# A graph network's first edge pass: GpSimd's gathers of a quad also wait for the factors of two quads back

### What is the reference?

```
Q, K, V = x@Wq+bq, x@Wk+bk, x@Wv+bv          # per node
E       = edge_attr@We+be                    # per edge
score   = exp(clip(sum_12(K[src]*Q[dst]/sqrt(12) * E), -5, 5))
h       = segment_sum(V[src]*score, dst) / (segment_sum(score, dst) + 1e-6)
x       = layernorm(x + h)
```

### Which lines change?

`edge_pass_pool` gets one more argument, `paced`. The first pass gives `q_done` for it: ahead of quad q's four gathers GpSimd now also waits until `q_done` counts q-1, that is until the factors of quad q-2 are made. The other passes give none.

```diff
-        def edge_pass_pool(pool, table, width, freed):
+        def edge_pass_pool(pool, table, width, freed, paced=None):
             for q in range(NQ):
                 k = q % GQ
                 wait(pool, freed, q - GQ + 1)
+                if paced is not None:
+                    wait(pool, paced, q - 1)
                 for j in range(TQ):
                     t = q * TQ + j
                     pool.indirect_dma_start(rows[:, k, j, 0:width], None, table,
...
-            edge_pass_pool(pool, kv_table, KV, msg_done)
+            edge_pass_pool(pool, kv_table, KV, msg_done, paced=q_done)
```

### What did one profiled run look like?

The page is one execution under the profiler, slowest core; times in us unless marked ns, Lnnn a source line. Parts: engine busy times, 40 slices in busy tenths (PEclk is TensorE's granted clock), DMA queues, the critical chain, the costliest instruction groups (busy, mean ns, idle before and its releaser), DMA issues.

```text
span 5355.5 us, 58541 instructions
## 1 busy us (share of the span) xinstructions
PE 2851.2 (53%) x16234; PEld 2421.3 (45%) x16234; DVE 1950.0 (36%) x4524; ACT 1384.0 (26%) x4351; POOL 3203.5 (60%) x3366
## 2 busy tenths in 40 slices
PE   6677777777666666666675553333334333333334
PEld 5555555555556655655563342222324222322224
DVE  4544444444456555555555111111113221111224
ACT  2111111111243333333334331111112121111113
POOL 4555555555526666666665666666665666666665
PEclk6777777777658777777777555555556555555555
DMA  6655555555543333333231111111112111111111
GB/s 189 172 151 150 145 150 149 144 150 143 143 109 83 82 83 83 82 84 82 83 81 40 34 34 35 35 35 35 36 35 45 35 35 35 35 35 35 34 35 45
DMA packets 337344, 431.74 MB, mean 81 GB/s; under 512 B 99312, under 2 KB 248675, under 8 KB 336941
## 3 DMA queue, kind: packets, MB, share of 16 engines
q0 software_dynamic: 133120, 245.58, 18.9%
q1 hardware_dynamic: 203917, 182.42, 12.6%
HBM read 406.71 MB, written 21.00 MB: 80 GB/s over the span
## 4 chain that ended last, share of the span: by engine, by line
another core or an unknown queue 39%; PE 24%; DVE 16%; issue 10%; ACT 5%; POOL 4%; DMA 1%; ACTq 0%; DVEq 0%; SPq 0%
PE bank L642 14%; POOL rows L550 4%; PE bank L655 2%; DVE same L1570 2%; DVE first_only L1266 2%; DVE same L1266 2%; PE bank L657 2%; DVE first_only L1408 2%; DVE prod L1338 2%; DVE score L1340 2%; DVE prod L1336 1%; PE bank L749 1%; PE bank L697 1%; ACT acc L942 1%
## 5 line engine op out<-in xcount | busy, mean ns | idle before, releaser
L642 PE MATMUL bank<-same,rows 128*96 128x128 f32 x4992 | 1055.5, 384 | 1462.5 <-issue 521.0
L642 PEld LDWEIGHTS bank<-same,rows 128*96 128x96 f32 x4992 | 913.1, 245 | 1586.3 <-issue 858.4
L550 POOL DMA_INDIRECT rows<-kv_table,src_idx x832 | 789.4, 949 | 712.4 <-DVE msg L1346 465.0
L550 POOL DMA_INDIRECT rows<-pair_table,src_idx x832 | 786.4, 945 | 525.2 <-issue 209.8
L550 POOL DMA_INDIRECT rows<-h_table,src_idx x832 | 788.8, 948 | 427.8 <-issue 232.0
L942 ACT COPY acc<-bank 96x511 f32 (+1 forms) x832 | 478.5, 575 | 2159.2 <-remote 1614.8
L550 POOL DMA_INDIRECT rows<-ci_table,src_idx x832 | 784.9, 943 | 411.8 <-issue 239.6
L1266 DVE TENSOR_TENSOR same<-bank,rank_col 128x512 f32<-128x512 f32 x624 | 420.9, 678 | 1000.3 <-remote 663.2
L1570 DVE TENSOR_SCALAR same<-iota_s,rank_col,src_hi 128x128 f32<-128x128 f32 x832 | 233.7, 359 | 899.0 <-remote 742.8
L655 PE MATMUL bank<-weights,first_only 97*128 97x96 f32 x1664 | 441.8, 359 | 72.3 <-issue 47.9
L642 PEld LDWEIGHTS bank<-same,msg 128*105 128x105 f32 x1664 | 300.8, 245 | 383.0 <-DVE same L1266 265.9
(11 more groups left out here) (173 smaller groups left out, 3232.7 us busy)
## 6 DMA issues: line engine op xcount, KB each, us to landing
first_only<-q_table SPq DMA_DIRECT2D x832, 72.0 KB
first_only<-in_attr_cols SPq DMA_DIRECT2D x104, 384.0 KB
first_only<-rank_rows SPq DMA_DIRECT2D x104, 256.0 KB
first_only<-keep_rows SPq DMA_DIRECT2D x104, 192.0 KB
rows<-kv_table,src_idx POOLq DMA_INDIRECT x832
rows<-pair_table,src_idx POOLq DMA_INDIRECT x832
rows<-ci_table,src_idx POOLq DMA_INDIRECT x832
rows<-h_table,src_idx POOLq DMA_INDIRECT x832
```

What stands on the lines that cost most here:

```text
L550: pool.indirect_dma_start(rows[:, k, j, 0:width], None, table, bass.IndirectOffsetOnAxis(ap=src_idx[:, t:t + 1], axis=0)).then_inc(rows_in ...
L642: mm = pe.matmul(out[0:nrow, here], left(j), right(j), start=(j == 0), stop=(j == TQ - 1), skip_group_check=True)
```

### What were the times without the change?

| | us |
|---|---|
| median of three runs | 5345.75 |
| the three runs | 5343.43, 5345.75, 5356.19 |
| profiled execution | 5357.31 |
| its span, first to last instruction | 5355.5 |
| mean granted TensorE clock, share of full speed | 0.647 |
| TensorE busy | 2851.2 (53% of the span) |
| GpSimd busy | 3203.5 (60%) |
| VectorE busy | 1950.0 (36%) |
| ScalarE busy | 1384.0 (26%) |

### Faster or slower?

Run time went down by 2.6%.

The changed kernel takes 5212.01 us (median of 8 runs, 5201.49 to 5216.12); the kernel before took 5347.35 us in 8 runs beside it. The ratio is 0.9743, with an interval of 0.973 to 0.9756: 135 us less, where 163 were forecast. The profiled execution took 5209.4 us.

What follows compares the result with a forecast made beforehand. In the first pass, GpSimd's gather runs, which hold TensorE's signals, and the VectorE chain freeing buffers stand in a row. Gains of 144 us steady, 6 at the start and 13 at the ends, together 163, gave 5183 us; range 5045 to 5362.

Steps and rivals of the forecast that it cites:

- Completions held by the runs: First edge pass: a TensorE completion falling into a run of gathers is acted on only after the run; `prod` 5.7 us late.
- VectorE's chain moves beside the run: First pass: the 3.01 + 0.27 us from `prod` to GpSimd's restart would lie beside the next gathers, not ahead of them.
- Runs of four, as each quad needs a signal of its own: First pass: with a run-ahead of two, GpSimd's runs become mostly four gathers, 6.1 us a quad instead of 6.93.
- The waits cost nothing: The 206 added GpSimd waits cost no time as instructions; a run of eight holding one still starts gathers 1.25 us apart.
- The signal's price: Idle time behind a run until TensorE's signal: 1.43 us after four gathers, 6.11 us a quad.
- The larger-gain rival: First pass: pairs stay together, signal 1.1 us after a run, 5.4 us a quad; 295 us less, 5051; chance 0.13.
- The second pass as measure: Second-pass waits bound the signal's price: 1.31 or 1.43 us after four gathers, 2.20 after eight, mean 1.67.
- Start, ends and the total: First pass: 6 us gained at the start, 13 in head and tail, 144 in the steady part; together 163 us.
- Slower: Rival: runs of four with the factors' signal third, 3.09 us behind, 7.77 us a quad; 152 us more, 5498; chance 0.17.
- TensorE as the bound at its slower level: Rival: first pass at TensorE's 1.2 GHz level, 6.5 us a quad; 89 us less, 5257; chance 0.15.
- double-buffering: By this rule, cutting run-ahead from four quads to two would raise or keep the time; 6.36 us said two suffice.

Runs made afterwards that it cites:

- pause: The kernel before with two GpSimd memsets of an unused tile behind every quad's four first-pass gathers, about 1.2 us: ratio 0.9725 to the kernel before.
- half of the rows: The changed kernel with two gathers a quad in place of four, from quad 4 on: ratio 0.8832 to the kernel before.
- no unused matmul: The changed kernel without the wide matmul in every quad whose result nobody uses: ratio 0.9691 to the kernel before.
- one wait: The changed kernel without the wait for `msg` where GpSimd waits for the factors: ratio 0.9647 to the kernel before.
- run-ahead of one quad: The changed kernel with its new wait one quad stricter, for the factors of quad q-1: ratio 0.9774 to the kernel before.

### Why was the prediction right, and where it was not?

**Completions held by the runs: right for the signal that sets the pace, too wide as a rule.** Three experiments bear it out from different sides: gaps in the runs bring the signals (pause), shorter runs bring them sooner (half of the rows), less TensorE work does not (no unused matmul). The Trainium skill's "Perfetto Trace Analysis" (Tensor Engine Instruction) has a matmul's end as an estimate. That leaves the modelled 6.3 us open as a size; but where nothing was held the count lay 0.01 to 0.02 us behind the modelled end, the pause added nothing to TensorE, and `prod` came 1.27 us after the fourth gather, so not the estimate but the run made it late. The prediction had every completion in a run wait for the run's end. In the changed kernel those of the first 2 us did not, and in the kernel before 11 of 66 waits of `prod` ended before the run did, by up to 2 us.

**VectorE's chain moves beside the run: right.** `msg` no longer releases GpSimd; 3.0 + 0.27 us left the pair's cycle.

**Runs of four, as each quad needs a signal of its own: wrong.** This is the first step that failed. Each quad does need its own signal, but the second one of a pair comes early in the run and is not held (403.77, above), so GpSimd does not stop for it and the runs stayed eight long. GpSimd's wait before a run fell to 2.6 us and not to 1.4.

**The waits cost nothing: wrong.** This is the second. I had taken the cost from a wait that was met already, inside a run. Where GpSimd really waits, two waits cost it 0.65 us behind `prod` and one 0.16, once a run.

**The signal's price: right in sum, by luck.** I forecast runs of four with 1.43 us behind them, 6.11 us a quad. What came is 9.72 + 2.01 + 0.65 = 12.38, 6.19 a quad. With one wait the same run would give 9.72 + 2.01 + 0.16 = 11.89, 5.95 a quad, an estimate from these numbers: the longer runs took off what the second wait put on. The larger-gain rival had the pairs right and the signal's 1.1 us wrong. Runs of four at 6.05 us came only with a single wait.

**The second pass as measure: right.** Its 2.20 us behind a run of eight is near the 2.01 of the changed kernel and the 0.16 of a single wait together.

**Start, ends and the total.** 7 us at the start, 6 forecast; about 6 in head and tail, 13 forecast; 135 in the steady part, 144 forecast. (Outside the steady part the pass has 139 gathers, not 127: twelve lie ahead of 60 us.) That makes 148 us between the profiled executions for 163; the medians lie 13 us closer still. That the 5212 measured lies 29 us above the 5183 forecast, as much as one wait saves, is chance.

**The rivals.** Slower needed 2.25 us behind a run of four; the runs of four that occurred had 1.34. TensorE as the bound at its slower level did not come: the clock rose to 0.80 to 0.84, and even at 0.66 the cycle held. The Trainium skill's "Trainium Kernel Development and Optimization" (Best Practices) asks for double-buffering, to overlap DMA with compute. A run-ahead of two quads is still that, so by the rule the change need not cost time; the prediction took it otherwise. With a run-ahead of one quad the trace agrees in part: VectorE then waits 299 us in 900 for the rows, but a quad takes 6.29 us, only 0.13 more than the 6.16 of the changed kernel.

### What carries over to other kernels?

When a producer fills buffers ahead of a consumer, look at which event restarts it, not only at how far ahead it may run: of all events that prove the buffer free, a stricter one may fall earlier in the cycle. If long runs of gathers delay another engine's signals, test it by putting a pause into the run; a kernel that gets faster by added idle work has told where its time goes. A wait that another wait implies is not free where the engine really stops there.

### What did the runs show of the hardware?

TensorE's signals were held by GpSimd's gathers: `prod` started 0.82 us behind a run of two, 1.23 (with one wait, where the run ends at 413.57) and 1.27 (pause) behind four, 2.01 behind eight in the changed kernel. The length of the run is not all: behind the eight of the kernel before it was 1.10. Nor is every signal held that falls into a run: in the changed kernel those of the first 2 us were not. GpSimd's two memsets added nothing: 1.27 with them, 1.23 without. SyncE was slower too. In the kernel before 55% of its window loads fell into a run of gathers, in the changed kernel 82%, and in the cycles above the eight of a pair took 4.37 and 10.87 us to issue:

```profile
409.10 4.37 SPq L398 DMA_DIRECT2D first_only<-q_table  x8
```

```profile
403.72 10.87 SPq L398 DMA_DIRECT2D first_only<-q_table  x8
```

The signals between VectorE and ScalarE were not held: in the cycle above, the second quad's `prod` to `msg` takes 3.1 us (405.21 to 408.35) in the middle of a run, and 3.0 us between runs in the earlier trace rows. What holds TensorE and SyncE while gathers are issued stays open: the trace shows that `q_done` itself is counted late, and not why.
